# Attention scores of a wavelet image kernel in eight 32x64 tiles of TensorE, with score and transpose banks shared

## The diff under test

A unit takes the place of a chunk as the step of the pipeline: one chunk along columns, two chunks (a pair) along rows, 48 units in all. Eight of the 24 fine column chunks come after the coarse column ones, and all 24 fine row chunks come last. `z_keys` and its copies are gone. A score matmul now has 32 channels of one slot as its rows, 64 queries as stationary columns and 32 or 64 keys of `z_t` as moving columns; slot s writes bank s, and two matmuls of 64 queries fill the two halves of its partitions. A unit has 32 such matmuls. Transposed weights are written to banks 0 and 1 of the same four banks, after the scores in them have been subtracted. Scores of the next unit wait until the transposes have been copied out. One reduction now spans the four banks.

```diff
-            def scores_less_max(n, blk, seg):
...
-                src = ps_score[:, bank, 0:size].rearrange("p (g k) -> p g k", k=seg.length)
-                nc.vector.tensor_reduce(row_max[:, bank, 0:groups], src, AX.X, ALU.max).then_inc(s_max, 1)
...
+            def scores_less_max(u):
+                seg = segment_of(u)
+                dve.wait_ge(s_score, u + 1)
+                src = ps_score[:, :, 0:seg.slot].rearrange("p s (g k) -> p s g k", k=seg.length)
+                most = row_max[:, u % 2].rearrange("p (s g) -> p s g", s=CHUNK)
+                nc.vector.tensor_reduce(most, src, AX.X, ALU.max).then_inc(s_max, 1)
...
+                if seg.fine:
+                    for half in range(2):
+                        slots = slice(2 * half, 2 * half + 2)
+                        nc.vector.tensor_tensor(dst[:, slots], src[:, slots], wide[:, slots], ALU.subtract).then_inc(s_sub, 1)
+                else:
+                    nc.vector.tensor_tensor(dst, src, wide, ALU.subtract).then_inc(s_sub, 2)
...
-                    for slot in range(CHUNK):
-                        rows = slice(CH * slot, CH * (slot + 1))
-                        done = nc.scalar.activation(z_keys[rows, (n + 2) % 4:(n + 2) % 4 + 2, slot], src[rows].rearrange("p (cp k) -> p cp k", cp=2),
-                                                    ACT.Identity, bias=1.0)
...
-                            out = ps_score[:, nth % 2].rearrange("p (s par k) -> p par s k", s=CHUNK, k=g.length)
-                            first = g.asked * part + PART * blk
-                            last = mm(out[:, part], asking[:, first:first + PART], z_keys[:, n % 4, :, keys], start=True, stop=True)
...
+            def scores(u):
+                g, p = segment_of(u), pair_with(u)
+                pe.wait_ge(s_qc, u + 1)
...
+                    pe.wait_ge(s_sub, 2 * u)
+                if u >= 2:
+                    pe.wait_ge(s_ptc, 2 * (u - 1))
+                for group in range(g.groups):
+                    cp, part = divmod(group, g.parts)
+                    if not g.rows:
+                        cp = u - first_unit(p)
+                    keys = slice(PART * cp + g.length * part, PART * cp + g.length * (part + 1))
+                    for blk in range(max(g.asked // PART, 1)):
+                        to = g.length * part + PART * blk + (PART * cp if g.rows and g.fine else 0)
+                        for upper in (cp,) if g.rows and not g.fine else range(2):
+                            first = g.asked * group + PART * blk + (HALF * upper if g.asked >= PART else 0)
+                            asking, rows = slice(first, first + HALF), slice(HALF * upper, HALF * (upper + 1))
+                            for s in range(CHUNK):
+                                chans = slice(CH * s, CH * (s + 1))
+                                last = mm(ps_score[rows, s, to:to + g.length], q_t[chans, u % 2, asking], z_t[chans, p % 2, keys],
+                                          start=True, stop=True)
+                last.then_inc(s_score, 1)
+
+            def transposed_weights(u):
+                g = segment_of(u)
+                pe.wait_ge(s_exp, u + 1)
+                if u + 1 < STEPS:
+                    pe.wait_ge(s_sub, 2 * u + 3)
+                if u >= 1:
+                    pe.wait_ge(s_ptc, 2 * u)
+                for half in range(2 if g.fine else 1):
+                    for k in range(4):
+                        col = BLOCK * half + PART * k
+                        last = nc.tensor.transpose(ps_score[:, half, PART * k:PART * (k + 1)], prob[:, u % 2, col:col + PART], identity)
+                    last.then_inc(s_pt, 1 if g.fine else 2)
...
+            def unit_step(n):
+                if segment_of(n):
+                    scores(n)
+                if segment_of(n + 1):
+                    queries(n + 1)
+                if segment_of(n - 3):
+                    outputs(n - 3)
+                if pair_at(n, TOKENS) is not None:
+                    transposed_tokens(pair_at(n, TOKENS))
+                if segment_of(n - 1):
+                    transposed_weights(n - 1)
+                if segment_of(n - 2):
+                    attended(n - 2)
```

More of the change, by code:

```diff
@@ L47, with __init__ @@
 class Segment:
-    def __init__(self, length, queries, weights, chunks, rows, band, first):
+    def __init__(self, length, queries, weights, chunks, rows, band, first, first_pair):
         self.length, self.queries, self.weights, self.rows, self.band = length, queries, weights, rows, band
@@ L54, in __init__ @@
         self.asked = HEADS * queries
[L55 to L60, removed]
+        self.chunks = 2 if rows else 1
+        self.groups = self.parts * self.chunks
+        self.fine = length == HALF
+        self.columns = 2 * BLOCK if self.fine else BLOCK
@@ L63 @@
+        self.slot = self.columns // CHUNK
+        self.first, self.end = first, first + chunks // self.chunks
+        self.first_pair, self.end_pair = first_pair, first_pair + chunks // 2
 SEGMENTS = []
 for _length, _queries, _weights, _chunks, _rows, _band in (
-        (HALF, HALF, HIGH, 24, False, 0),
+        (HALF, HALF, HIGH, 16, False, 0),
         (QUARTER, QUARTER, LOW, 2, False, 0), (QUARTER, QUARTER, HIGH, 6, False, 1),
-        (HALF, HALF // 2, HIGH, 8, True, 0),
+        (HALF, HALF, HIGH, 8, False, 2),
@@ L68 @@
         (QUARTER, QUARTER // 2, LOW, 2, True, 0), (QUARTER, QUARTER // 2, HIGH, 6, True, 1),
[L69 to L76, removed]
+        (HALF, HALF // 2, HIGH, 24, True, 0)):
+    SEGMENTS.append(Segment(_length, _queries, _weights, _chunks, _rows, _band, SEGMENTS[-1].end if SEGMENTS else 0,
+                            SEGMENTS[-1].end_pair if SEGMENTS else 0))
@@ L79, in place_of, with segment_of @@
+STEPS = SEGMENTS[-1].end
+PAIRS = SEGMENTS[-1].end_pair
+def segment_of(unit):
+    return next((s for s in SEGMENTS if s.first <= unit < s.end), None)
 def place_of(pair):
-    seg = segment_of(2 * pair)
-    k = pair - seg.first // 2
-    return (seg, seg.band + k // 4, k % 4) if seg.length == HALF else (seg, seg.band + k, 0)
+    seg = next(s for s in SEGMENTS if s.first_pair <= pair < s.end_pair)
+    k = pair - seg.first_pair
+    return (seg, seg.band + k // 4, k % 4) if seg.fine else (seg, seg.band + k, 0)
@@ L86, in pair_of @@
 def pair_of(rows, length, band, j):
     return next(p for p in range(PAIRS) if (lambda s, b, i: (s.rows, s.length, b, i) == (rows, length, band, j))(*place_of(p)))
[L90 to L105, removed]
@@ L108, in last_output, with first_unit, last_unit, pair_with @@
-def last_output(step):
-    return max((m for n in range(3, step) for m in outputs_of(n)), default=None)
+def first_unit(pair):
+    seg = place_of(pair)[0]
+    return seg.first + (pair - seg.first_pair) * (1 if seg.rows else 2)
+def last_unit(pair):
+    return first_unit(pair) + (not place_of(pair)[0].rows)
+def pair_with(unit):
+    return next(p for p in range(PAIRS) if first_unit(p) <= unit <= last_unit(p))
+def pair_at(step, ahead):
+    return next((p for p in range(PAIRS) if first_unit(p) == step + ahead), None)
@@ L528, in _ @@
             last_coarse = pair_of(True, QUARTER, BANDS, 0)
-            for p in range(PAIRS):
-                if p + 6 < PAIRS:
-                    load_pair(p + 6)
+            stores = {last_unit(p) + STORE: p for p in range(PAIRS)}
+            for n in range(-STATS, STEPS + STORE):
+                ahead = pair_at(n, LOAD)
+                if ahead is not None:
+                    load_pair(ahead)
+                p = stores.get(n)
+                if p is None:
+                    continue
                 store_pair(p)
@@ L610, in scale, with sum_of_heads @@
                 nc.gpsimd.tensor_tensor(to, tokens, share.unsqueeze(3).to_broadcast([PART, CHUNK, 2, CH]), ALU.mult).then_inc(s_z, 1)
[L612 to L617, removed]
+            def sum_of_heads(u):
+                p, seg = pair_with(u), segment_of(u)
+                pool.wait_ge(s_scaled, 2 * u + 2)
+                if u >= 1:
+                    pool.wait_ge(s_outc, u)
@@ L618, in sum_of_heads @@
                 span = 2 * PART
-                heads = by_head[:, (p if count == 2 else m) % 2, 0:2 * span]
-                nc.gpsimd.tensor_tensor(head_pairs[:, 0:span], heads[:, 0:span], heads[:, span:2 * span], ALU.add).then_inc(s_pairsum, count)
-                if m % 2 == 0 and p >= 2:
+                heads = by_head[:, u % 2, 0:2 * span]
+                nc.gpsimd.tensor_tensor(head_pairs[:, 0:span], heads[:, 0:span], heads[:, span:2 * span], ALU.add).then_inc(s_pairsum, 1)
+                if u == first_unit(p) and p >= 2:
@@ L622, in sum_of_heads @@
                     pool.wait_ge(s_store[p % 2], stored(p - 2))
-                pool.wait_ge(s_pairsum, m + count)
+                pool.wait_ge(s_pairsum, u + 1)
                 to = lines(out_ring[:, p % 2, 0:PART])
[L625 to L635, removed]
+                if not seg.rows:
```

(150 more changed lines are left out.)

312 lines of the change are left out of this document (99 added, 213 removed).

## The program it belongs to

```python
for axis in (1, 2):
    X = _layernorm(x, g, b)
    Q, K, V = (X @ wq + bq), (X @ wk + bk), (X @ wv + bv)     # reshaped to B, H, W, HEADS, KD
    if axis == 1:
        A = softmax(einsum('bqwnd,bkwnd->bwnqk', Q, K) * KD ** -0.5, axis=-1)
        Y = einsum('bwnqk,bkwnd->bqwnd', A, V)
    else:
        A = softmax(einsum('bhqnd,bhknd->bhnqk', Q, K) * KD ** -0.5, axis=-1)
        Y = einsum('bhnqk,bhknd->bhqnd', A, V)
    x = Y.reshape(B, H, W, HEADS * KD) @ wp + bp
...
att = _axial_mhsa(batched, hp_p)                               # coarse level 32x32, fine level 64x64
cur = _idwt2(concatenate([cur, hp + gain * att]))
...
trend = _moving_average(x, 25)
ys = einsum('bmnc,cmk->bknc', rfft(x - trend)[:, :64], w_real + 1j * w_imag)
return trend + irfft(ys)
```

## The kernel as it stood

| | before |
|---|---|
| median of the runs | 325.27 us (324.39 to 326.3) |
| the profiled execution's own time, and span of its slowest core | 325.81 us, 323.9 us |
| busy share of the span: TensorE, weight loads, VectorE, ScalarE, GpSimd | 92%, 77%, 78%, 72%, 49% |
| score matmuls L1207 and L1202 | 480 instructions, 89.6 us busy |
| copies into z_keys on ScalarE, L1009 | 68, 25.3 us busy |
| VectorE subtraction of the row maxima, 128x512 | 0.69 us each |
| attended values of a fine column chunk, 16 instructions | 1.07 us |
| TensorE busy, 60 to 100 us and 200 to 250 us | 38.93 of 40, 50.00 of 50 |
| VectorE busy, the same stretches | 37.86 of 40, 35.36 of 50 |
| granted TensorE clock, die 0 and die 1 | 0.997, 0.997 |

### Profiler output for the unedited kernel

The page is one execution under the profiler, slowest core; times in us unless marked ns, Lnnn a source line. Parts: engine busy times, 40 slices in busy tenths (PEclk is TensorE's granted clock), DMA queues, the critical chain, the costliest instruction groups (busy, mean ns, idle before and its releaser), DMA issues. The chain is left out here.

```text
span 323.9 us, 8775 instructions; the slowest of 8 cores (321.9 to 323.9 us)
## 1 busy us (share of the span) xinstructions
PE 299.2 (92%) x3144; PEld 249.7 (77%) x3144; DVE 253.4 (78%) x530; ACT 233.6 (72%) x563; POOL 158.7 (49%) x243
## 2 busy tenths in 40 slices
PE   1888899999997999999999999999999999999772
PEld 1787687877866887878888888888888888788672
DVE  5899988899999677777856556778575988987883
ACT  3857786877765686877876767799888899886121
POOL 6454545563543442444355445665666755544400
PEclk9999999999999899999999999999999999999999
DMA  7950005100000000000011111221222222112105
GB/s 157 225 58 4 0 2 127 25 16 17 12 8 18 0 18 16 5 16 17 15 23 32 29 24 34 37 47 27 37 54 49 34 60 42 20 32 49 36 24 132
DMA packets 38182, 12.77 MB, mean 39 GB/s; under 512 B 32283, under 2 KB 35867, under 8 KB 38140
## 3 DMA queue, kind: packets, MB, share of 16 engines
q1 hardware_dynamic: 38140, 12.22, 18.7%
HBM read 6.71 MB, written 4.19 MB: 34 GB/s over the span
## 5 line engine op out<-in xcount | busy, mean ns | idle before, releaser
L1207 PE MATMUL ps_score<-z_keys,q_t 128*128 128x256 f32 (+1 forms) x352 | 84.1, 365 | 1.3 <-issue 0.9
L734 DVE TENSOR_REDUCE row_max<-ps_score 128x8 f32<-128x512 f32 (+2 forms) x88 | 58.3, 662 | 27.4 <-PE ps_score L1207 22.5
L1207 PEld LDWEIGHTS ps_score<-z_keys,q_t 128*128 128x128 f32 x352 | 57.4, 192 | 6.4 <-issue 1.2
L739 DVE TENSOR_TENSOR prob<-ps_score,row_max 128x512 f32<-128x512 f32 (+1 forms) x88 | 58.7, 667 | 3.0
L1227 PE MATMUL ps_u<-prob_t,values 64*32 64x256 f32 (+3 forms) x1280 | 54.8, 295 | 0.8 <-issue 0.5
L997 ACT ACTIVATE prob<-prob 128x512 f32<-128x512 f32 (+1 forms) x88 | 53.3, 606 | 2.9 <-DVE prob L739 2.9
L935 ACT ACTIVATE u_t<-ps_u 128x512 f32<-128x512 f32 (+1 forms) x64 | 31.4, 491 | 32.0 <-PE ps_u L1227 31.7
L1183 PE MATMUL ps_q<-z_t,w_score 128*128 128x128 f32 x384 | 53.7, 284 | 0.0
L1183 PEld LDWEIGHTS ps_q<-z_t,w_score 128*128 128x128 f32 x384 | 48.6, 195 | 6.3 <-issue 5.3
L935 ACT ACTIVATE prob_t<-ps_prob_t 128x512 f32<-128x512 f32 (+1 forms) x88 | 48.0, 574 | 4.7 <-PE ps_prob_t L1258 4.3
L620 POOL TENSOR_TENSOR head_pairs<-by_head 128x256 f32<-128x256 f32 x47 | 39.9, 849 | 20.6 <-DVE by_head L766 20.4
(11 more groups left out here) (126 smaller groups left out, 360.3 us busy)
## 6 DMA issues: line engine op xcount, KB each, us to landing
x_rows<-in_x SPq DMA_DIRECT2D x8, 256.0 KB, 5.8
fine<-out_ring SPq DMA_DIRECT2D x24, 64.0 KB
x_in<-fine SPq DMA_DIRECT2D x24, 64.0 KB, 2.8
out<-row_diffs SPq DMA_DIRECT2D x4, 256.0 KB, 3.4
fine_out<-out_ring SPq DMA_DIRECT2D x12, 64.0 KB
x_rows<-fine_out SPq DMA_DIRECT2D x24, 32.0 KB
coarse_rows<-low SPq DMA_DIRECT2D x4, 128.0 KB, 3.0
x_rows<-high SPq DMA_DIRECT2D x2, 256.0 KB, 4.2
```

The costliest lines, as they stand in the source:

```text
L734: nc.vector.tensor_reduce(row_max[:, bank, 0:groups], src, AX.X, ALU.max).then_inc(s_max, 1)
L739: nc.vector.tensor_tensor(dst, src, row_max[:, bank, 0:groups].unsqueeze(2).to_broadcast([PART, groups, seg.length]), ALU.subtract).then_i ...
L1207: last = mm(out[:, part], asking[:, first:first + PART], z_keys[:, n % 4, :, keys], start=True, stop=True)
```

## A guess before measuring

TensorE was taken to bound the kernel; with overlapping loads, savings of 3 us (fine columns), 6 (fine rows) and 2 (coarse rows), less 1 to 2 of stalls, gave 10 us less: 315.5, predicted as 316 us, range 304 to 343.

## Measured

Run time went down by 7.8%.

| | before | after |
|---|---|---|
| median | 325.6 us | 300.64 us |
| span of the slowest core of the profiled run | 323.9 us | 297.8 us |
| TensorE busy | 299.2 us | 269.2 us |
| weight loads busy | 249.7 us | 228.6 us |
| VectorE busy | 253.4 us | 241.2 us |

The ratio is 0.9221, with a 95% interval of 0.9178 to 0.9264: 7.8% faster. One of the four timed executions of the changed kernel was a slow one (304.75 us, with one die at a lower granted clock); it is in the median and not in the ratio.

The account below looks back on a forecast made before the run.

Parts of the forecast that it names:

- What bounds the kernel: Where the change acts, TensorE bounds the kernel: busy 92% of the span, one instruction group behind the other in the column stage.
- The price of the scores: Per unit on TensorE: 0.8 to 1.0 us if weight loads of different row groups overlap, 1.8 us if they queue.
- The likelier case: Weight loads of different row groups overlap on TensorE, so a unit's scores take 64 x 12.4 ns, some 0.8 to 1.0 us.
- The length of the loop: Loop through the shared banks: 5.4 us with scores of 0.9 us, 6.3 with 1.8; 5.5 counted in the column stage.
- The baseline of the column stage: Before the change, a chunk takes 5.6 us from one first score group to the next in the column stage.
- The other stages: Savings: 12 fine row units 0.5 us each (6 us), four coarse row units 2 us, eight coarse column units nothing.
- The costs: One buffer of scores instead of two costs 1 to 2 us in stalls.
- The key copies on ScalarE: The key copies, 25 us on ScalarE, were not on the path.
- The way to the slower side: Loads queue: fine column units take 6.2 us, coarse ones 0.7 us more, rows stay level, about 345 us; slower 0.38.

## Review

### Why the prediction was right in direction and wrong in size

The main cause of the gain is the price of the score matmuls on TensorE, the engine that was busy in every stage. Taken from start to start, the scores cost 78 us before (24 fine column chunks of 1.83, 8 coarse ones of 1.02, 4 coarse row pairs of 1.23, 12 fine row pairs of 1.76) and 40 us after (36 fine units of 0.84, 8 coarse column units of 0.79, 4 coarse row units of 0.95). Of these 38 us, 26 stayed in the span. The evidence is the order of the matmuls alone: with the same 32 matmuls a unit issued slot by slot, so that neighbours share their rows of the array, a fine unit's scores took 1.49 us instead of 0.84, and the kernel took 329.4 us instead of 300.6, 1% more than before the change. Its scores cost 74 us in all, 4 less than before the change. So the rebuilding with scores at about the old price gives nothing. What is not shown is whether the rows of the array or the bank of the output make the difference: each of the four row groups writes a bank of its own, and the order changed both together.

Point by point:

- **What bounds the kernel.** Said: TensorE. Right. Its busy time fell from 299.2 to 269.2 us and the span by 26.1.
- **The price of the scores.** Said: 0.8 to 1.0 us a unit if loads of different row groups overlap, 1.8 if they queue. Measured: 0.84. The likelier case came true, and the runs show what it hangs on: 13 ns an instruction when consecutive matmuls go round the four row groups (and their banks), 23 ns when they share rows and alternate halves of the columns, 37.5 ns in one and the same tile. That the price of 32-column loads would hold for loads of 64 columns had no row behind it and was luck. The Trainium skill's page TensorEngine Tiling (Array Packing), section Key Properties, says that different tiles can load weights and multiply in parallel; the trace agrees, with 13 against 37.5 ns.
- **The length of the loop.** Said: 5.4 us in the fine column stage with scores of 0.9, rounded up to 5.5 because VectorE's own work would be as long. Measured: 5.0 to 5.1. This step failed, and it was most of the miss. The sum of its terms was 5.35 and came out as 5.08: the wide reduction took 1.22 us, not 1.4 (the price of two narrow ones added up), the attended values 1.00 from start to start, not 1.1 (the end of a matmul group in the trace lies about 0.1 us behind the start of the next), the scores 0.84, not 0.9; the transposes took 0.1 more than said, and the handovers 0.34 as said. Nor was VectorE's work as long as the loop: it was busy 4.0 to 4.5 us a unit.
- **The baseline of the column stage.** Said: 5.6 us a chunk, from two score groups. That chunk had no transposes of tokens, which come every other chunk; two chunks took 11.36 us, 5.68 each. Over the stage the 24 chunks took 140.0 us, 5.83 each with the stalls, and after the change 124.7 us, 5.19 each. So the stage gave 15.3 us where 3 were forecast. Over 24 steps the loop, 5.04 instead of 5.5, is about 11 us of this difference of 12, and the baseline 2; the stalls are about as long in both kernels. These 12 us are most of the 15 us between 316 and 300.6.
- **The other stages.** Said: 6 us from the fine rows, 2 from the coarse rows, 0 from the coarse columns. Measured: 9.6 for 11 of 12 pairs, 3.0, and 2.6. The coarse columns gained because their scores fell too, from 1.02 to 0.79 us a chunk, 1.8 us in all.
- **The costs.** Said: 1 to 2 us of stalls for one buffer of scores. No run parts this term from the rest. The trace shows 3.3 us more at the start until the first scores (2.0 by the median of the eight cores) and 1.1 more at the end. A part of the start is the clock and not buffers: the trace has TensorE at its full granted clock from 24.2 us on, and from 19.4 us before the change, so the eight matmuls just ahead of the first scores took 1.91 us instead of 1.06. Why it rose later is open. A burst of 2.2 us of VectorE work ahead of a reduction made one unit 8.24 us long instead of about 5.0, with 2.23 us of idle time and a granted clock of 0.71 behind it, but the kernel before had such a step too, of 9.41 us instead of 5.7, with a clock of 0.60.
- **The key copies on ScalarE.** Said: not on the path. Right for the kernel before: leaving most of them out there gained 0.6% (324.15 us). But the new loop can't carry them. Put back ahead of the copies of transposed weights they cost 42 us (342.75 us, with 43.2 us of TensorE waits for that copy); at the end of ScalarE's step 13 us (313.86 us), nearly all of it in the row units, where 5.8 us of ScalarE's work and 0.6 us of waiting for transposed tokens made fine units of 6.4 us instead of 5.4. Their removal gives little by itself and is needed for the gain.
- **The way to the slower side.** Said: if loads queue, 345 us. With loads that queue in part, by the slot-by-slot order, the kernel took 329.4 us. A fine column unit took 5.66 us there where 6.2 were said: its scores took 1.49 us and not 1.8, and the rest of the loop was 0.2 us shorter, as above.

Twice the instructions of the four-tile form paid off. With 128 stationary queries and half the score instructions a unit's scores took 1.05 us and the kernel 309.8 us, against 0.84 and 300.6 with 64; on cores at a like clock (0.992 and 0.991) it was 300.6 against 295.7 us, so about 5 us are the form's. There is a limit close by, though. With every score matmul issued twice the kernel took 379.4 us, of which 41.4 us were more busy time and 34.1 us were idle gaps on TensorE inside a run of matmuls that wait for nothing. Of 28 gaps 27 ended 2.2 to 2.9 us after the start of a 16 KB packet on the instruction queue. The changed kernel has three such gaps, 2.5 us in all.

### What to carry to other kernels

Tiles by rows paid here only with an order in which consecutive matmuls go round the row groups and their banks; check the distance between instructions, not their number, and keep an eye on gaps that follow packets on the instruction queue. A baseline is taken over a whole period of the pipeline (here two chunks), with its stalls apart, and a loop is added up from start to start. When buffers are merged, look again at each engine that was off the path: what stands ahead of the copy that frees the merged buffer is now in the loop.

### What the runs showed of the hardware

- Spacing of fp32 score instructions with 32 rows and 64 stationary columns: 13 ns round the row groups, 23 ns in the same rows with alternating column halves, 37.5 ns in the same tile; 15 ns round the row groups within one half of the columns (0.95 us in the coarse row units). The Trainium skill's page TensorE: Matmul & The Clock Gate, Part 3 on packing small matmuls, says that a weight load overlaps with matmuls in flight only when the row group differs. The spread from 13 to 23 ns agrees, though each row group also had its own bank; the step from 37.5 to 22 ns (both with 32 moving columns; 1.38 us in the coarse column units) differs, since there the row group is the same and only the half of the columns changes. The measurement decides: the column half matters as well.
- 32 moving columns cost about as much as 64: 64 instructions took 0.79 us to the next start with 32 (coarse column units) and 0.84 with 64 (fine ones).
- 128 stationary columns in four row groups: 33 ns an instruction. With 64 it was 13 ns in eight tiles (2.5 times less) and 15 ns in four (2.2 times less).
- With 256 TensorE instructions of scores a unit, loads included, score groups had 23 gaps without a wait, the longest 2.7 us; with 128 none fell inside a score group. The gaps ended 2.2 to 2.9 us after the start of a 16 KB packet on the instruction queue, in 27 of 28 cases.
- Behind a stall TensorE ran at the lower level of its clock for a time. In the changed kernel, after 2.23 us of idle time, the granted clock was 0.71 from 84 to 88 us, and attended values took 1.86 us instead of 1.00. In the kernel before, after 1.85 us, it was 0.60 from 104 to 108 us, and a score group took 1.71 us instead of 0.87.
